# Field reading moved into the first selection of a graph network kernel, and other lane operands in its ranking

**Trace summary.** How to read it: one execution, slowest core, us unless ns; L and a number is a source line. 1 busy time by engine, 2 the same in 40 slices (tenths; PEclk the granted TensorE clock), 3 DMA queues, 4 the chain that set the end, 5 groups by cost and what they waited for, 6 DMA issues and landing times. The chain is left out here.

```text
span 9654.2 us, 224105 instructions
## 1 busy us (share of the span) xinstructions
PE 6906.3 (72%) x65909; PEld 5562.1 (58%) x65909; DVE 7112.8 (74%) x11423; ACT 4643.7 (48%) x13851; POOL 5746.8 (60%) x6132
## 2 busy tenths in 40 slices
PE   9877866677772177799566866775678767867777
PEld 8755545455552166799445744563457545766666
DVE  6655555555554577799877977797779677979997
ACT  0245544455442266544676067506740675069920
POOL 0377877878873166533465556565555466648874
PEclk9955555655555555555666966796679667955587
DMA  9466656664335799744577967896789578936685
GB/s 339 102 175 174 173 157 173 174 160 111 74 73 187 252 304 300 223 122 122 183 267 279 356 241 267 295 343 216 268 295 329 196 271 291 350 132 231 231 313 210
DMA packets 1139377, 2162.48 MB, mean 224 GB/s; under 512 B 391662, under 2 KB 607726, under 8 KB 1138510
## 3 DMA queue, kind: packets, MB, share of 16 engines
q1 hardware_dynamic: 812062, 1231.35, 43.2%
q0 software_dynamic: 224928, 663.45, 18.1%
q10 hardware_dynamic: 101904, 261.43, 8.3%
HBM read 1227.26 MB, written 928.49 MB: 223 GB/s over the span
## 5 line engine op out<-in xcount | busy, mean ns | idle before, releaser
L522 POOL DMA_INDIRECT messages_in_parts<-WORK,goal x1850 | 1995.9, 1079 | 1198.2 <-ACT WORK L690 678.5
L491 POOL DMA_INDIRECT edge_rows<-WORK x1664 | 2103.8, 1264 | 900.5 <-issue 495.0
L923 PE MATMUL psum<-BIG,WORK 128*128 x11840 | 1587.6, 303 | 888.8 <-ACT WORK L690 499.0
L1219 DVE TENSOR_TENSOR WORK<-WORK,psum 128x1024 bf16<-128x1024 uint8 x1480 | 1706.9, 1216 | 625.4 <-remote 554.9
L690 ACT CAST WORK<-psum 128x432 bf16<-128x432 f32 (+1 forms) x4440 | 1762.8, 547 | 607.4 <-remote 386.8
L923 PEld LDWEIGHTS psum<-BIG,WORK 128*128 128x128 bf16 x11840 | 1130.9, 130 | 1345.1 <-issue 920.5
L541 POOL TENSOR_TENSOR BIG<-BIG,WORK 128x48 f32 x2220 | 1213.4, 547 | 973.4 <-ACT WORK L706 393.5
L1016 DVE TENSOR_TENSOR WORK<-lane_k,slot_part 128x1024 bf16<-128x1024 bf16 x2220 | 1548.6, 730 | 23.8 <-remote 18.3
L951 PE MATMUL psum<-WORK 128*128 128x144 bf16 x14800 | 1259.9, 235 | 330.6 <-DVE WORK L1016 270.5
L951 PEld LDWEIGHTS psum<-WORK 128*128 128x128 bf16 x14800 | 1099.2, 147 | 491.7 <-issue 384.6
L929 PE MATMUL psum<-BIG,WORK 128*128 x17760 | 986.7, 215 | 423.4 <-issue 244.7
(11 more groups left out here) (180 smaller groups left out, 10278.3 us busy)
## 6 DMA issues: line engine op xcount, KB each, us to landing
WORK<-messages_in_parts SPq DMA_DIRECT2D x1850, 288.0 KB, 4.5
WORK<-parts_by_slot SPq DMA_DIRECT2D x444, 640.0 KB
BIG<-edge_rows SPq DMA_DIRECT2D x148, 1040.0 KB
messages_in_parts<-BIG ACTq DMA_DIRECT2D x37, 2880.0 KB
WORK<-blocks_by_edge SPq DMA_DIRECT2D x416, 256.0 KB
edge_rows<-BIG ACTq DMA_DIRECT2D x1, 76960.0 KB, 250.2
BIG<-whole_messages SPq DMA_DIRECT2D x370, 193.5 KB, 2.4
whole_messages<-BIG ACTq DMA_DIRECT2D x37, 1920.0 KB
```

What stands on the lines that cost most here:

```text
L491: pool.indirect_dma_start(rows_dram, bass.IndirectOffsetOnAxis(ap=at_stage[g][:, j:j + 1], axis=0), row_buf[g][:, j, :], None).then_inc(s_ ...
L522: pool.indirect_dma_start(unit_dram, bass.IndirectOffsetOnAxis(ap=goal[1 - d][:, t:t + 1], axis=0), msg[c].rearrange("p k f -> p (k f)"), ...
L923: m = pe.matmul(o, select[c % GB][:, k, :], V3[:, ds(b * W3, W3)], start=True, stop=True)
L1219: m = v.tensor_tensor(SEL[c % GB], part_row[c // GB][:, c % GB, :], here_p.to_broadcast([128, T * K]), ALU.is_equal)
```

**Starting point.**

| what | value |
|---|---|
| median of 3 runs | 9616.55 us (9603.76 to 9671.03) |
| the profiled execution, its own time | 9655.91 us |
| its span | 9654.2 us, mean granted TensorE clock 0.649 |
| PE, DVE, ACT, POOL busy | 72%, 74%, 48%, 60% |
| DMA, all 16 engines | 2162.48 MB, mean 224 GB/s |
| load of parts in a selection, five batches (parts_by_slot) | 640.0 KB |
| load of rows, five batches (edge_rows) | 1040.0 KB |
| store of the messages of a batch (whole_messages, by its load back) | 193.5 KB |

**Task.**

```python
# layer 0: messages with edge features
m     = relu(x[src] + edge_attr)                  # one row of 48 per edge
neigh = segment_sum(m, dst, num_segments=N)
x     = layernorm(x + (1 + eps) * x + neigh)
# layer 1: twice x = segment_sum(w * x[dst], src); layer 2: two graph convolutions over (src, dst)
# layer 3: relu(segment_sum(edge_weight * (x @ w)[src], dst) + b)
```

**Patch.** In the ranking, the one-hots of the target compare with lane numbers that lie in PSUM as 32-bit floats, and those of the source with the 16-bit lane numbers; before, both used 8-bit lane numbers in SBUF. The reading of the fields is no stage of its own any more: in the first selection, which is unrolled, each group of five batches is loaded once (four buffers), its fields taken, its targets found, and its parts turned and written, two groups ahead of their use. Each batch's row of the shift table is written to DRAM ahead of the ranking, and loaded to all lanes with the rows of the group. The clearing of the sums for the first pass goes from VectorE to GpSimd.

```diff
-        lane_r = sb("lane_r", [128, NBX * RC], U8)
-        lane = sb("lane", [128, NB])
+        lane = sb("lane", [128, NBX])
         here = sb("here", [128, 1])
         minus1 = sb("minus1", [128, 1])
         lane_ck = lane_c[:, :].rearrange("p (m c) -> p m c", c=CI)
-        lane_rk = lane_r[:, :].rearrange("p (m c) -> p m c", c=RC)
...
-        rows = [TMP[:, s * GB * K * ROW:(s + 1) * GB * K * ROW].rearrange("p (t k c) -> p t k c", k=K, c=ROW)
-                for s in range(2)]
+        hit = sb("hit", [128, 2, GB])
+
+
+        rows = [(AGG, TMP)[s // 2][:, s % 2 * GB * K * ROW:(s % 2 + 1) * GB * K * ROW].rearrange("p (t k c) -> p t k c", k=K, c=ROW)
+                for s in range(4)]
+        shift_rows = H[:, 2 * EC:2 * EC + 3 * NBX].rearrange("p (c b) -> p c b", b=NBX)
...
+        shift = [carve(128, [GB, NBX]) for _ in range(4)]
+        group_u8 = [carve(K * GB, [T], U8) for _ in range(2)]
...
+        lane_p = bank[6][:, 0:NBX * RC].rearrange("p (m c) -> p m c", c=RC)
...
-            sp.dma_start(shift_dram, run[:, :]).then_inc(s_shiftw, 16)
+            for k, (a, b) in enumerate(CHUNKS):
+                sp.dma_start(shift_dram[a:b, :], shift_rows[0:b - a, k, :]).then_inc(s_shiftw, 16)
...
-            sp.wait_ge(s_shiftw, 16)
-            sp.dma_start(shift, shift_dram.rearrange("a b -> (a b)").unsqueeze(0).to_broadcast([128, NB * NB])).then_inc(s_shiftb, 16)
-
-            def load_rows(i, s):
-                sp.dma_start(rows[s].rearrange("p t k c -> p t (k c)"),
-                             rows_v[:, ds(i * RING + s * GB, GB), :]).then_inc(s_rows[s], 16)
+            def load_rows(g):
+                wait_past(sp, s_z, GB * (g - 3))
+                sp.dma_start(rows[g % 4].rearrange("p t k c -> p t (k c)"), rows_v[:, g * GB:(g + 1) * GB, :]).then_inc(s_rows[g % 4], 16)
+                wait_past(sp, s_found, g - 3)
+                sp.dma_start(shift[g % 4].rearrange("p a b -> p (a b)"), shift_dram[g * GB:(g + 1) * GB, :].rearrange("t b -> (t b)")
+                             .unsqueeze(0).to_broadcast([128, GB * NBX])).then_inc(s_rows[g % 4], 16)
             for g in range(RB):
                 sp.wait_ge(s_scat[g], TURNS * 16 * RC)
-
-            sp.wait_ge(s_zeroed, 32 * FILLS)
-
-            def load_fields(i):
-                for s in range(2):
-                    wait_past(sp, s_took, i * 2 + (s - 1))
-                    sp.sem_inc(s_sp_turn, 1)
-                    wait_past(sp, s_found, i * 2 + (s - 1))
-                    sp.sem_inc(s_sp_turn, 1)
-                    load_rows(i, s)
-
-            rounds(sp, PAIRS, load_fields)
+            sp.wait_ge(s_shiftw, 16 * len(CHUNKS))
+            for g in range(2):
+                load_rows(g)
+            sp.wait_ge(s_value, 1)
+            load_rows(2)
...
-                        if kind == "edge":
-                            sp.wait_ge(s_z, i * RING + (s + 1) * GB)
-                            sp.sem_inc(s_sp_turn, 1)
-                            load_rows(i + 1, s)
...
+                    for g in range(GROUPS):
+                        sp.wait_ge(s_gdram[g % 2], 16 * (g // 2 + 1))
+                        wait_past(sp, s_sel, GB * (g - 1))
+                        load_parts(g // 2, g % 2)
+                        if g + 3 < GROUPS:
+                            load_rows(g + 3)
...
+                        if t % GB == 0:
+                            pool.wait_ge(s_found, t // GB + 1)
                         pool.wait_ge(s_z, t + 1 + cut_before(q))
                         pool.wait_ge(s_noted, t + 1)
                         pool.indirect_dma_start(
                             z_dram, bass.IndirectOffsetOnAxis(ap=goal[1 - d][:, t:t + 1], axis=0),
                             z_row[c].bitcast(I32), None).then_inc(s_store[c], 16)
...
+                if q == 0:
+                    pool.memset(AGG, 0.0).then_inc(s_cleared, 1)
+                pool.wait_ge(s_cleared, q + 1)
...
-            def take_fields(i):
-                for s in range(2):
-                    cols = ds(i * RING + s * GB, GB)
-                    act.wait_ge(s_rows[s], i * 16 + 16)
-                    act.copy(slot_part[SRC][:, cols, :], rows[s][:, :, :, D])
-                    act.copy(meta_b[:, cols, 0:K], rows[s][:, :, :, D + 1])
-                    act.copy(w_s[:, cols, :], rows[s][:, :, :, D + 2]).then_inc(s_took, 1)
+            def take_fields(g):
+
+                cols = slice(g * GB, (g + 1) * GB)
+                act.wait_ge(s_rows[g % 4], 32 * (g // 4 + 1))
+                act.copy(slot_part[SRC][:, cols, :], rows[g % 4][:, :, :, D])
+                act.copy(meta_b[:, cols, 0:K], rows[g % 4][:, :, :, D + 1])
+                act.copy(w_s[:, cols, :], rows[g % 4][:, :, :, D + 2]).then_inc(s_took, 1)
+
+            def write_group(g):
+
+                act.wait_ge(s_gturn, g + 1)
+                wait_past(act, s_gdram[g % 2], 16 * (g // 2))
+                act.copy(group_u8[g % 2], bank[5 + g % 2][0:K * GB, 0:T]).then_inc(s_gcopy, 1)
+                act.wait_ge(s_gcopy, g + 1)
+                act.dma_start(part_rows[SRC][g * GB * K:(g + 1) * GB * K, :], group_u8[g % 2]).then_inc(s_gdram[g % 2], 16)
...
-            rounds(act, PAIRS, take_fields)
-            write_parts(SRC, 1)
             copy_parts(0, X)
+            act.wait_ge(s_const, 17)
+            take_fields(0)
+            take_fields(1)
+            write_group(0)
+            write_group(1)
...
+                    for t in range(BATCHES):
+                        g = t // GB + 2
+                        if t % GB == 0 and g < GROUPS:
+                            take_fields(g)
+                        if t % GB == 3 and g < GROUPS:
+                            write_group(g)
+                        add_degrees(t)
+                        note_unit(t)
...
+            for k, (a, b) in enumerate(CHUNKS):
+                m = pe.matmul(bank[5][0:b - a, k * NB:(k + 1) * NB], chosen[:, a:b], run[:, :], start=True, stop=True)
...
-            pe.wait_ge(s_took, 2 * PAIRS)
-            turn_parts(SRC)
+            def turn_group(g):
+                pe.wait_ge(s_took, g + 1)
+                wait_past(pe, s_gcopy, g - 1)
+                flat = slot_part[SRC][:, g * GB:(g + 1) * GB, :].rearrange("p t k -> p (t k)")
+                pe.matmul(bank[5 + g % 2][0:K * GB, 0:T], flat, ident_b[:, :], start=True, stop=True).then_inc(s_gturn, 1)
+
+            turn_group(0)
+            turn_group(1)
...
+                        if kind == "edge" and t % GB == 1 and t // GB + 2 < GROUPS:
+                            turn_group(t // GB + 2)
...
+            step(v.scalar_tensor_tensor(chosen[:, :], batch_no[:, :], stop[:, 0:1], begun[:, :], ALU.is_lt, ALU.mult))
+            step(v.memset(shift_rows[:, :, NB:NBX], float(U)))
+            product()
+            for k, (a, b) in enumerate(CHUNKS):
+                step(v.tensor_copy(shift_rows[0:b - a, k, 0:NB], bank[5][0:b - a, k * NB:(k + 1) * NB]))
...
-                    m = equal(oh[k][g % RS], lane_rk, blk[k][:, ds(n * RC, RC)])
+                    m = equal(oh[k][g % RS], lane_p if k == DST else lane_ck[:, :, 0:RC], blk[k][:, ds(n * RC, RC)])
...
-            step(v.tensor_copy(lane_rk, lane_ck[:, :, 0:RC]))
+            step(v.tensor_copy(lane_p, lane_ck[:, :, 0:RC]))
...
-            def find_shifts(i, mark):
-                its_block = load_blocks(dve, batch_regs, batch_block[SRC][0:1, ds(i * RING, RING)])
-                for s in range(2):
-                    cols = ds(i * RING + s * GB, GB)
-                    dve.wait_ge(s_rows[s], i * 16 + 16)
-                    wait_past(dve, s_found, i * 2 + (s - 1))
-                    for j in range(GB):
-                        v.scalar_tensor_tensor(hit[s][:, j, :], lane[:, :], rows[s][:, j, 0, D + 3:D + 4],
-                                               shift[:, ds(its_block[s * GB + j] * NB, NB)], ALU.is_equal, ALU.mult)
-                    mark(v.tensor_copy(u_dblk[:, cols], rows[s][:, :, 0, D + 3]))
-                    v.tensor_reduce(u_shift[:, cols], hit[s], AX.X, ALU.add).then_inc(s_found, 1)
-
-            stepped_rounds(PAIRS, 2, find_shifts)
-            dve.wait_ge(s_found, 2 * PAIRS)
-            dve.wait_ge(s_const, 19)
-            step(v.tensor_scalar(u_valid, u_dblk, float(NB), None, ALU.is_lt))
-            step(v.tensor_tensor(u_shift, u_shift, u_here, ALU.add))
-            step(v.tensor_tensor(u_a, u_shift, u_trash, ALU.subtract))
-            step(v.tensor_tensor(u_a, u_a, u_valid, ALU.mult))
-            step(v.tensor_tensor(goal[SRC][:, :], u_a, u_trash, ALU.add))
-            v.sem_inc(s_target, 1)
-            step(v.memset(AGG, 0.0))
-            dve.wait_ge(s_took, 2 * PAIRS)
+            dve.wait_ge(s_meta, TURNS * RB)
+            dve.wait_ge(s_zeroed, 32 * FILLS)
             dve.wait_ge(s_x, 48)
+            dve.wait_ge(s_const, 17)
+
+            def find_shifts(g):
+                cols = slice(g * GB, (g + 1) * GB)
```

(96 more changed lines are left out.)

**Outcome.** New time over old: 1.0262, so slower.

| | before | with the change |
|---|---|---|
| median, same chip, 10 runs each | 9629.31 us | 9888.36 us |
| ratio (95% interval) | | 1.0262 (1.0236 to 1.0287) |
| profiled execution, its span | 9654.2 us | 9917.4 us |
| ranking: first scatter's start to last one's end | 364.8 to 3011.8, 2647.0 us | 369.5 to 3276.7, 2907.2 us |
| for one of the 416 groups | 6.36 us | 6.99 us |

The change is slower by 2.6%. The stages, read from the two timelines, account for all of it: 260.2 us more in the ranking, 296.0 us less between the stages, 294.1 us more in the selection, and nothing after that; the sum is 258 us, 4.7 us more pass ahead of the first scatter, and the medians differ by 259 us.

What follows compares the result with a forecast made beforehand. GpSimd's scatters were taken to set the ranking's pace, with TensorE the next limit. 290 and 305 us off and 170 us on made 425 us off, or 9190 us, with a range of 9000 to 9360 us.

Steps and rivals of the forecast that it cites:

- four unheld scatters make a faster ranking: Ranking: new lane operands cut VectorE's hold on GpSimd from 1.25 to 0.4-0.6 us a group, 290 us off over 416 groups.
- not far below: Ranking: TensorE was called the next limit after GpSimd, close to it; no size was given.
- The reading stage leaving the path: Between last scatter and selection: 330 us with TensorE idle goes, some 25 us stay, 305 us off.
- The cost in the selection: Selection: added shifts, VectorE work and queued parts make five batches 11 to 11.5 us instead of 9, 170 us on.
- The strongest way to slower: Ranking hold unchanged, selection 15 us for five batches, 440 us on, 305 off, about 9750 us; slower had chance 0.04.

**Why the prediction was wrong.**

Forecast were 9190 us (9000 to 9360) and a faster kernel; it took 9888.36 us against 9629.31 before. The forecast had three terms: 290 us off in the ranking, 305 us off by the reading stage that leaves the path, 170 us on in the selection. Measured were 260 on, 296 off and 294 on.

**The step that failed: that four unheld scatters make a faster ranking.** The step was this: VectorE's two one-hots stretch GpSimd's scatters by 1.25 us a group, the new lane operands leave 0.4 to 0.6 us of that, and since GpSimd sets the pace, a group takes 0.7 us less. Its first half was right, and more than right. In the kernel before, the two one-hots stretched one scatter in four (331 of 1312 between 600 and 2700 us took over 1.1 us, the middle one of these 2.19 us; the mean of all was 1.264 us), and with one operand in PSUM and the other 16-bit the mean fell to 0.961 us. The Trainium skill's page "SBUF — State Buffer", section "Who interferes with whom", says that a VectorE instruction with two inputs in SBUF contends with a GpSimd instruction that reads SBUF. The traces agree for the pair of one-hots with all inputs in SBUF, 16-bit too (322 scatters met such a pair, all took over 1.1 us, the middle one 1.77 us). They don't for one alone: in the changed kernel the source's one-hot still has both inputs in SBUF, and of the 299 scatters that it overlapped only 21 took over 1.1 us, none over 1.2 us. What makes the difference was not tested.

What failed is the inference that the hold was only a cost. It also spaced the scatters. When they all follow each other every 1.26 us, TensorE's signals come late (142 of 255 for the lookup, the middle one of these 4.59 us), VectorE and ScalarE stand still for them, and GpSimd runs dry about every second group: 724 us idle between 1000 and 2600 us where it had been 328. So a group took 6.99 us instead of 6.36, and 416 of them 260 us more. This is the main cause of the measured outcome, and it is shown by adding work: the changed kernel with 1.28 us of useless fills on GpSimd for each group took 0.9890 of the time before, where without them it took 1.0262. With the 8-bit lanes put back it took 0.9996, and a group 6.41 us where on the same chip the change's ranking took 7.12 (in the kernel with the loads reordered), so the lane operands alone are responsible for the ranking; with about 0.4 us of fill ahead of each scatter it took 0.9875 and 36 of 280 signals were late, so some space between scatters is enough and no long break is needed.

The trace of the kernel before had hints. TensorE and ScalarE worked through a group in 4.9 us there when nothing stopped them (TensorE began the counts of two groups in a row at 2004.39 and 2009.29 us), so their work left room; but 27 of 294 lookup signals came late already. I put TensorE "not far below" GpSimd, and did not ask whether what VectorE and ScalarE wait for depends on the scatters. The busy time of an engine doesn't show how late its signals come. The Trainium skill's page "Perfetto Trace Analysis", section "Tensor Engine Instruction (MATMUL, LD_WEIGHTS)", says that the ends of matmuls are a model and not observed. The trace bears it out as far as it goes: with the change the modelled ends of the lookup stand up to 5.6 us ahead of the signals.

**The reading stage leaving the path: right.** Forecast were 305 us, measured 296: from the last scatter to the first store it was 323.8 us (3011.8 to 3335.6, which the forecast had as 2998 to 3327) and is 27.8, where some 25 were forecast.

**The cost in the selection: the mechanism right, the size off.** Forecast was that the parts of a group queue behind the rows and shifts of a later group and that five batches take 11 to 11.5 us instead of 9; they took 13.02, 294 us in all and not 170. VectorE waited 330.9 us for the parts between 3400 and 4200 us. With the rows asked for one group later, and nothing else changed, the wait fell to 0.2 us (in 500 us) and five batches took 10.39 us. So of the 4.0 us, 2.6 are the order of loads, which alone is more than the 2 to 2.5 us forecast for everything that moved in; the other 1.4 come with the shifts loaded and the search on VectorE, with DMA 88% busy, and were not taken apart.

**The strongest way to slower, as given,** was that the 16-bit compare holds GpSimd as long as before and the selection reaches 15 us for five batches. The hold all but vanished instead, and five batches took 13.02 us; the kernel became slower on the side that I had booked as a gain.

Had the ranking stayed as it was, the move would still have gained nothing: with the old lanes its ratio is 0.9996, for what the empty stage gave back (296 us) the longer selection took away (294 us). With both mended, the lanes put back and the parts first, the kernel took 0.9777 of the time before.

What stays open: through what the scatters hold up TensorE's signals. It isn't the PSUM operand (present in both kernels with pauses, absent in the one with 16-bit lanes in SBUF for both, which still had 85 of 306 signals late), and not the clock (below). Since the ends of matmuls are modelled, it also stays open whether the signals alone were late or the last step of the work too. That the matmuls were merely slow doesn't fit: in 129 of the 142 late cases the two signals that follow the lookup's came together with it, 0.10 us from the first to the third in the middle, where the modelled ends of the three spread over 0.85 us. That the fills help by the time they take, and by nothing else that they do, is argued: no wait without a fill was tried.

**What to carry to other kernels.**

Before an engine is freed from a hold, ask what the hold was pacing: here the engine that issues many small indirect transfers became too fast for TensorE's signals, and a short useless pause tests that in one run. Read a wait that is named "remote" by the times of the semaphore updates: signals of separate works that arrive 0.05 us apart, much closer than the works themselves follow each other, point to something that held them up together. When loads are moved into a running stage, write down the order of the one queue that issues them; a load that is needed soon must not stand behind a wait that belongs to a later one.

**What the runs showed of the hardware.**

- With indirect scatters of 128 rows of 208 bytes issued every 1.26 us, 142 of 255 lookup signals of TensorE came over 1 us late, at most 5.6 us; with a fill of 0.41 us between the scatters (a group of four in 6.16 us) 36 of 280 did. VectorE's and ScalarE's signals came within 0.02 us of their instructions' ends in both.
- SyncE's instructions are slowed too, but in the kernel before as well: between 1000 and 2600 us 244 of its 2001 recorded instructions lasted 0.6 to 0.8 us with the change, 200 of 2186 before it, and 43 of 2277 with the spread pauses; half of all took 0.03 us or less.
- TensorE's granted clock isn't what slowed the ranking. With the change it stood at 0.98 of 2.4 GHz from 400 to 600 us and at about half, 1.2 GHz, later, with the same 3.4 matmuls a microsecond; with spread pauses the rate was 3.9 at half clock, with one pause 3.9 at full clock. What the clock is worth is small beside the 2.6%: two executions with one pause, at a mean granted clock of 0.77, took 9640.88 and 9645.84 us, and two at 0.64 took 9667.67 and 9668.96 us. Stretches of the changed kernel, of the spread pauses, and of the single pause:

```profile
400.00:600.00 200.00, 140.78 (x687) 100.05 (x688) 97.62 (x201) 90.05 (x288) 109.04 (x114) 0.98 0.62 164
1000.00:1500.00 500.00, 350.33 (x1716) 250.82 (x1715) 245.21 (x505) 224.33 (x714) 275.20 (x288) 0.51 0.59 156
```

```profile
1000.00:1500.00 500.00, 397.19 (x1943) 286.24 (x1942) 274.85 (x567) 254.59 (x810) 445.68 (x648) 0.50 0.63 174
```

```profile
1000.00:1500.00 500.00, 394.20 (x1937) 286.21 (x1937) 275.94 (x567) 255.53 (x808) 413.11 (x404) 1.00 0.66 175
```
